# Rwkv and retention blocks with routed experts: all five engines' turn orders replaced, the second block's weight load cut into eight turns

**Profile.** One profiled execution on the slowest core, in us unless ns is written; L12 is line 12 of the kernel. 1 busy time (PEld: TensorE's weight loads), 2 busy tenths in 40 slices (PEclk: granted clock), 3 DMA queues, 4 the chain that ended last, 5 costly groups with the idle time before them and its releaser, 6 DMA issues.

```text
span 730.4 us, 13064 instructions
## 1 busy us (share of the span) xinstructions
PE 597.5 (82%) x4172; PEld 505.0 (69%) x4172; DVE 414.8 (57%) x1166; ACT 351.5 (48%) x669; POOL 377.7 (52%) x396
## 2 busy tenths in 40 slices
PE   3489969998289888798979887999668699987892
PEld 2379968677267777788979886666434269986792
DVE  5744227797859963635056023879998896342002
ACT  2345656773158455554766554331111124665461
POOL 0467877432376337766775777124000276367762
PEclk9999989999599999998999998999799799999996
DMA  8295124001213012242231231000201012114313
GB/s 335 73 337 70 38 68 92 30 27 48 77 48 41 22 51 73 82 74 43 75 115 38 53 111 50 10 16 25 58 0 29 14 48 45 51 38 120 73 48 105
DMA packets 45120, 50.20 MB, mean 69 GB/s; under 512 B 14456, under 2 KB 36344, under 8 KB 45056
## 3 DMA queue, kind: packets, MB, share of 16 engines
q0 software_dynamic: 11776, 24.14, 14.3%
q1 hardware_dynamic: 33280, 25.23, 10.9%
HBM read 32.04 MB, written 17.29 MB: 68 GB/s over the span
## 4 chain that ended last, share of the span: by engine, by line
PE 48%; POOL 17%; DVE 14%; issue 10%; DMA 7%; ACT 3%; SPq 0%; ACTq 0%; DVEq 0%; POOLq 0%
PE bank L598 12%; POOL xs L1041 10%; PE bank L578 10%; POOL tokens_out L1051 7%; PE bank L585 6%; PE bank L677 5%; DMA xs<-tokens_in,idx_in 5%; PE bank L705 4%; PE bank L524 2%; PE bank L559 2%; DVE zT L1184 1%; PE bank L504 1%; ACT mixer L761 1%; PE bank L514 1%; DVE mixer L1321 1%
## 5 line engine op out<-in xcount | busy, mean ns | idle before, releaser
L1051 POOL DMA_INDIRECT tokens_out<-ys,idx_out x184 | 190.2, 1034 | 172.8 <-ACT ys L872 126.9
L1041 POOL DMA_INDIRECT xs<-tokens_in,idx_in x184 | 179.4, 975 | 161.2 <-DVE owner L1200 84.6
L598 PE MATMUL bank<-w,hT 128*128 x1288 | 180.9, 284 | 15.7 <-ACT ys L872 10.2
L598 PEld LDWEIGHTS bank<-w,hT 128*128 128x128 f32 x1288 | 164.1, 196 | 32.9 <-issue 31.6
L804 ACT ACTIVATE w_up<-w 128x728 f32 (+1 forms) x184 | 130.7, 718 | 106.2 <-PE bank L578 63.0
L578 PE MATMUL bank<-xT_kept,w_up 128*128 128x128 f32 x1104 | 155.9, 292 | 4.4 <-DVE hT L1220 2.3
L578 PEld LDWEIGHTS bank<-xT_kept,w_up 128*128 128x128 f32 x1104 | 145.3, 206 | 12.4 <-issue 6.7
L1220 DVE TENSOR_TENSOR hT<-gate,bank 128x384 f32<-128x384 f32 x92 | 50.7, 551 | 101.4 <-PE bank L578 71.0
L1236 DVE SCALAR_TENSOR_TENSOR x<-yg,cw,x 128x128 f32<-128x128 f32 x128 | 37.2, 339 | 116.2 <-DMA yg<-tokens_out 116.1
L585 PE MATMUL bank<-xT_kept,w_up 128*128 128x128 f32 x736 | 98.7, 284 | 0.7 <-issue 0.7
L585 PEld LDWEIGHTS bank<-xT_kept,w_up 128*128 128x128 f32 x736 | 91.6, 197 | 7.9 <-issue 7.1
(11 more groups left out here) (167 smaller groups left out, 631.1 us busy)
## 6 DMA issues: line engine op xcount, KB each, us to landing
yg<-tokens_out SPq DMA_DIRECT2D x64, 128.0 KB, 2.5
w<-in_w SPq DMA_DIRECT2D x8, 536.0 KB, 8.5
w<-in_w SPq DMA_DIRECT2D x8, 512.0 KB, 9.3
xs<-tokens_in,idx_in POOLq DMA_INDIRECT x184, 2.8
tokens_out<-ys,idx_out POOLq DMA_INDIRECT x184, 2.3
tokens_in<-xn SPq DMA_DIRECT2D x8, 256.0 KB, 6.6
tokens_in<-xn SPq DMA_DIRECT2D x8, 254.0 KB, 2.6
out<-x SPq DMA_DIRECT2D x8, 128.0 KB
```

What stands on the lines that cost most here:

```text
L598: last = mm(y, hT[0:n_f, n % 2, c * P:(c + 1) * P], w_of(k, e, WD[k] + c * P, P, n_f), start=(c == 0), stop=(k == 0 and c == CH[k] - 1))
L1041: pool.indirect_dma_start(xs[:, j % RING, :], None, xn_dram[KIND[f]][b], tile_rows(idx_in, b, j))\
L1051: pool.indirect_dma_start(ys_dram[b], tile_rows(idx_out, b, j), ys[:, j % RING, :], None)\
```

**Starting point.**

| what | value |
|---|---|
| median of three runs | 732.11 us |
| profiled execution | 732.31 us, span 730.4 us |
| TensorE busy (matmul) | 597.5 us, 82% |
| VectorE busy | 414.8 us, 57% |
| GpSimd busy | 377.7 us, 52% |
| ScalarE busy | 351.5 us, 48% |
| gather, L1041, x184 | 975 ns each |
| scatter, L1051, x184 | 1034 ns each |
| chain that ended last | PE 48%, POOL 17%, DVE 14%, issue 10%, DMA 7% |

**Computes.**

```python
x = x + 0.5 * ffn0(norm(x))       # pass f = 0
x = x + rwkv(norm(x))             # 1: token mixing, a scan over the 1,024 tokens
x = x + 0.5 * ffn0(norm(x))       # 2
x = x + 0.5 * ffn1(norm(x))       # 3
x = x + retention(norm(x))        # 4: 16 heads of 8, decayed attention
x = x + 0.5 * ffn1(norm(x))       # 5

# ffn0: 8 experts, top 2, weights by softmax; 128 -> 344 -> 128
h = silu(xt @ Wg[e]) * (xt @ Wu[e]);  y = h @ Wd[e]
# ffn1: 8 experts, top 2; 128 -> 512 -> 128, with biases; the router has a hidden layer
h = silu(xt @ we1[e] + be1[e]);  y = xt + sum of w[n, e] * (h @ we2[e] + be2[e])
```

**Patch.** The turn strings of all five engines are new; no generator takes other steps than before, but `later_loads`, in which the weight load of the second block is eight steps and not one. All of the new strings are shown for SyncE, GpSimd and VectorE; of TensorE's, the lines around the pass (3, 1) and the beginning of (5, 0); ScalarE's is left out.

```diff
--- before.py
+++ after.py
@@ -85,42 +85,41 @@
 
 TURNS = {
     "sp":
-        "e b a d a2 b2 c5 a6 b4 c b2 a6 c b6 a4 b4 a2 b2 a4 d4 b4 e4",
+        "b a e a2 b2 d c13 a4 c a2 b6 a6 c b6 a4 b4 a2 b2 a4 d4 b4 e4",
     "pe":
...
-        "b2 d b2 a b2 d b2 a d b d b2 a b2 a b2 d b d a b a b2 d b2 d b2 d b2 d b9 c8 b c2 b c5 b c2 b c2 b c2 b6 c2 "
-        "b c2 b c5 b c2 b c3 e2 a c e c2 d c e c a c2 e c2 d c2 a c2 d c a2 c e d c d a2 d c2 d c a c a e d a d2 a c "
...
+        "d b2 a b2 a b2 d b d a b a b2 d b2 a b2 d b2 a b2 d b2 d b e d b a2 b a d2 b2 d b d b12 c10 b c2 b c2 e c a "
+        "e c2 a e c2 a2 c2 e c2 d c2 a c2 e d c e a c2 d c2 a c2 d c d a c a c2 e c2 d c2 a c2 d c2 a c2 d c d a c a "
...
     "pool":
-        "f b g e a d c a c12 e c11 e5 d4 e4 a e a e a e6 d5 b e5 d14 f23 c23 e18 d3 e2 d e3 d4 f2 d3 f2 d4 f2 d3 f2 "
-        "d5 f6 c8 f6 c f c f2 c2 g c4 e2 c4 e2 c2 e2 c e8 d3 e2 d3 e2 d2 e2 d e2 d2 e d3 f2 d f2 d3 f2 d2 f2 d2 f2 d "
-        "f13 c20 e2 c3 e16 d4 e2 d2 e2 d e d16 f23",
+        "c e a f a c10 e2 c3 e2 c3 e2 c2 e2 c5 b2 a e a e a e10 g d2 e3 d8 f2 d4 f2 d4 f2 d6 f17 c10 e2 c6 e2 c e2 c3 "
+        "e4 c3 e12 d e d22 f12 c4 f2 c f2 c2 f2 c f2 c f3 c g c e2 c2 e2 c e2 c e2 c2 e2 c5 e2 c e11 d10 f4 d5 f2 d3 "
+        "f2 d5 f15 c18 e2 c5 e21 d16 f2 d7 f21",
     "dve":
-        "g f c e b d a b8 g b5 e b5 c b c b2 c8 a c3 a c2 a c a c a c a c2 a c a12 f a3 d a5 b3 a b2 a b a b2 a b2 a "
-        "b a b4 a b a b3 a b2 a b2 a b2 a b2 a b a b2 a b2 a b3 a b5 a b8 a b5 c b c b2 c8 a c5 a2 c3 a c3 a c2 a c2 "
-        "a c2 a c2 a c2 a c a c a c6 a c3 a c2 a c4 a c2 a c a c a c a c2 a c a6 b4 a b a b2 a b2 a b2 a b4 a3 b3 a b "
-        "a b a b2 a b3 a7 c15 f c10 b76 c10 b c5 b9 c b c2 b c b c2 b c b2 c b c3 b c3 b c3 b c11 b c b c2 b2 c b c b "
-        "c b c2 b c b2 c54 b10 c10",
+        "b g f a d c e b8 d b5 e b5 c b c b2 c7 a c4 a7 c3 a c a g a6 c a c f c2 a7 b3 a b3 a b a b2 a b2 a b4 a2 b4 "
+        "a b2 a b2 a b3 a b a b a b2 a b a b a b a b5 a b3 a b3 a b4 a2 b6 c2 b2 c5 a c3 a c2 a c3 a c2 a c a c4 a c2 "
+        "a c2 a c a c a c2 a c a c a c a c5 a c3 a c3 a c4 a2 c3 a c a c a c3 a b2 a b3 a b2 a b a b3 a b4 a3 b2 a b "
+        "a b a b a b2 a b3 a9 c15 f c10 b96 c10 b c6 b3 c2 b c b c2 b c b3 c84 b10 c10",
 }
 
 
@@ -406,9 +405,8 @@
 
         @block.sync
         def _(sp):
-            def load_w(k):
-                for e in range(E):
-                    sp.dma_start(w_all[k][:, e * WIDE[k]:(e + 1) * WIDE[k]], (w0_in, w1_in)[k][e]).then_inc(ld_w[k], 16)
+            def load_w(k, e):
+                sp.dma_start(w_all[k][:, e * WIDE[k]:(e + 1) * WIDE[k]], (w0_in, w1_in)[k][e]).then_inc(ld_w[k], 16)
 
             def rows(b):
 
@@ -441,7 +439,9 @@
                 yield
                 sp.dma_start(bias_raw[:, :], bias_in[:, F1:F1 + P]).then_inc(ld_bias, 16)
                 yield
-                load_w(1)
+                for e in range(E):
+                    load_w(1, e)
+                    yield
                 for i in range(2):
                     sp.dma_start(gn[:, i:i + 1], gn_in[0:1, i * P:(i + 1) * P].rearrange("a b -> b a")).then_inc(ld_ret, 16)
                 sp.dma_start(scale[:, 0:1], decay_in[0:1, 0:1].to_broadcast([P, 1])).then_inc(ld_ret, 16)
@@ -470,7 +470,8 @@
             sp.dma_start(const[:, :], const_in).then_inc(ld_const, 16)
             sp.dma_start(colv[:, :], cols_in).then_inc(ld_const, 16)
             sp.dma_start(bconst_raw[:, 0:B_SEL], bconst_in[:, 0:B_SEL]).then_inc(ld_bconst, 16)
-            load_w(0)
+            for e in range(E):
+                load_w(0, e)
             sp.dma_start(bconst_raw[:, B_SEL:NBC], bconst_in[:, B_SEL:NBC]).then_inc(ld_sel, 16)
             sp.dma_start(x[:, NT:2 * NT, :], x_in[:, NT:2 * NT, :]).then_inc(ld_x1, 16)
             weave(TURNS["sp"], rows(0), rows(1), later_loads(), results(0), results(1))
```

**Forecast.** TensorE was taken to set the time in most stages (busy 597.5 of 730.4 us), so only its idle time could be won: 10 us before pass (5, 0), 2 at 180 to 200 us, 2 on GpSimd; 732.1 - 14 = 718 us, range 704 to 732.

**Outcome.** Faster: a run takes 3.1% less time than it did.

The new kernel takes 707.7 us (median of 4 runs, 707.15 to 708.71); the kernel before took 731.6 us (727.64 to 732.35) beside it. The ratio is 0.9687, with a 95% interval of 0.9655 to 0.9719: 23.9 us less, against 14 us forecast. The span of the profiled execution is 706.0 us. TensorE is busy 586.5 us of it (597.5 before), VectorE 418.3, ScalarE 352.9 and GpSimd 381.3 us: the steps are the same.

What follows compares the result with a forecast made beforehand.

Steps and rivals of the forecast that it cites:

- The postponed steps of batch row 1: Before pass (5, 0): 29 retention steps move behind its start, winning half of TensorE's 20.2 us idle, the largest term, 10 us.
- The way to the other side: Moved retention steps wait behind projections, pass (5, 1) comes 23 us later: 745 us; slower by over 1% given 0.12.
- GpSimd: Scatters mixed among gathers in GpSimd's order: perhaps 2 us more gained.
- the gap at 180 to 200 us: TensorE idles 14.6 us there, on a routing chain that keeps its length; given 2 us.
- The weight load: Its turns stand in one run, so the transfer order stays and only the small bias row comes earlier; gives nothing.

**Why the prediction was right, and which steps of it were wrong.**

The kernel went from 731.6 to 707.7 us; forecast were 718 us and a range of 704 to 732, so direction and range held. That was luck in good part: the sum of 14 us was too small, and its largest term, 10 us, stood on steps that won no time by themselves.

**The main cause.** The chain of batch row 0 (its add after the pass (3, 0), norm, retention, routing for (5, 0)) comes earlier. Its retention is done at 503.5 us and not at 534.7. Two parts of the new orders make that, and with the rest of the new orders in place each is worth about 15 us.

The first part is the orders of the passes up to (3, 1), with which batch row 0's add after (3, 0) begins 26.4 us earlier. These are the first rows of batch row 0's add in VectorE's timeline; in brackets is the idle time before and what ended it. The kernel before, then the new one:

```profile
433.75 0.88 DVE L1236 SCALAR_TENSOR_TENSOR x<-yg,cw,x 128x128 f32<-128x128 f32 x3 [31.83 <-DMA yg<-tokens_out]
```

```profile
407.35 0.88 DVE L1237 SCALAR_TENSOR_TENSOR x<-yg,cw,x 128x128 f32<-128x128 f32 x3 [7.85 <-DMA yg<-tokens_out]
```

Two kernels show what this is worth. Both have the new orders behind (3, 1), and the ten steps told of below stand there too. The one with the old orders up to the end of (3, 1) took 738.4 us, the one with the new ones (SyncE's and the loads with them) 722.7 us. That is 15.7 us; the add begins 24.9 us earlier, the retention of batch row 0 ends 13.5 us earlier, the owners of (5, 0) and (5, 1) 13.6 and 13.7 us.

The second part is ten steps of that retention which TensorE takes inside the pass (3, 1) and no longer behind it. With them alone put back the kernel took 722.7 us, 15.0 us more than the new one; the retention ends 15.6 us later, the owners of (5, 0) and (5, 1) 15.2 and 16.1 us. The ten are the matmuls for the last two of the sixteen trios of product, scan, product and for what follows them in the retention. VectorE's timeline shows that the loss is waiting for them. The kernel with the ten steps put back:

```profile
495.61 0.69 DVE L1393 TENSOR_TENSOR mixer<-mixer,bank 128x512 f32<-128x512 f32 x1 [12.61 <-PE bank L678]
...
508.06 0.29 DVE L1408 TENSOR_SCALAR mixer<-bank 128x128 f32<-128x128 f32 x1 [7.07 <-PE bank L713]
...
513.78 0.75 DVE L1416 SCALAR_TENSOR_TENSOR mixer<-bank,gn,mixer 128x512 f32<-128x512 f32 x1 [2.23 <-PE bank L722]
```

and the same three instructions of the new kernel:

```profile
482.86 0.68 DVE L1393 TENSOR_TENSOR mixer<-mixer,bank 128x512 f32<-128x512 f32 x1
...
493.31 0.29 DVE L1408 TENSOR_SCALAR mixer<-bank 128x128 f32<-128x128 f32 x1 [5.04 <-PE bank L713]
...
498.12 0.75 DVE L1416 SCALAR_TENSOR_TENSOR mixer<-bank,gn,mixer 128x512 f32<-128x512 f32 x1 [1.32 <-PE bank L722]
```

VectorE stands for 12.6 us until TensorE is through with the pass (3, 1) and hands over the first projection, and waits 2.0 and 0.9 us longer than in the new kernel at the two next places: 15.5 us of waiting, against 15.6 us by which the retention ends later. I had expected 5 to 10 us, from five trios' worth of VectorE's work, 13.3 us; that work was the wrong thing to count. Two trios move, and what counts is the wait.

The two parts need each other. Under the old orders of the first passes the same trios begin 27.5 us later and run at the same pace until 515 us, past the end of (3, 1) at 508 us, and VectorE has no wait for TensorE ahead of the last two. That the ten steps would win nothing there is argued from this; no run had them with the old first passes. I had read the order strings for what was postponed and had not asked what was drawn ahead. VectorE's own string, in which b76 became b96 at this place, isn't enough for it: the kernel of 738.4 us has that change too.

**The postponed steps of batch row 1.** The prediction said that 29 retention steps of batch row 1 leave the gap before the pass (5, 0), and gave them 10 us, half of TensorE's idle time there. They did leave it, and the owners of (5, 0) came 44.7 us earlier. But the owners of (5, 1), on which the last pass hangs, gained nothing by it. With the new orders only up to the end of the pass (3, 1) and the old ones behind, the steps are in the gap again, and the owners of (5, 1) come at 632.1 us, against 632.6 in the new kernel. VectorE's work was moved, and the time between the two routings grew from 70 to 100 us. With GpSimd's old order for the last two passes in both, the kernel took 718.4 us with the steps postponed and 721.6 us without: 3.2 us, which the intervals (0.9797 to 0.9891 and 0.9865 to 0.9922) don't clear. This step failed: idle time of TensorE in a gap was taken for time that can be won, while the end hung on the chain of retention and routing that runs through VectorE and TensorE alternately.

**The way to the other side.** The prediction named it: each moved step waits behind a projection in TensorE's fixed order, and batch row 1's routing ends later, for 745 us. It is real. The new orders put behind the old pass (3, 1), with the ten steps behind it too, took 738.4 us, ratio 1.0113 [1.0067, 1.0158] to the kernel before; owners of (5, 0) 15.9 us earlier, of (5, 1) 15.2 us later. The new kernel escapes it because batch row 0's chain starts earlier and no longer waits for the end of the pass (3, 1).

**GpSimd.** It was given 2 us. Its old order for the last two passes in the new kernel costs 10.7 us (718.4 us). The last pass runs at GpSimd's pace: in the new kernel its 46 calls take 61.2 us from the first gather, 1.33 us each, of which GpSimd waits only about 3 us for other engines. GpSimd takes its calls in order, and in the old order it stands at the first gather of (5, 1), which waits for the owners, with results ready behind it. The timeline of GpSimd, with the old order for the last two passes in the new kernel:

```profile
620.59 0.97 POOL L1052 DMA_INDIRECT tokens_out<-ys,idx_out  x1 [0.30 <-issue]
631.82 0.98 POOL L1042 DMA_INDIRECT xs<-tokens_in,idx_in  x1 [10.27 <-DVE owner L1201]
...
636.89 1.00 POOL L1052 DMA_INDIRECT tokens_out<-ys,idx_out  x1 [0.30 <-issue]
638.20 0.98 POOL L1052 DMA_INDIRECT tokens_out<-ys,idx_out  x1 [0.30 <-issue]
```

and of the new kernel:

```profile
628.71 1.20 POOL L1052 DMA_INDIRECT tokens_out<-ys,idx_out  x1 [0.80 <-ACT ys L873]
630.21 1.04 POOL L1052 DMA_INDIRECT tokens_out<-ys,idx_out  x1 [0.30 <-ACT ys L873]
631.55 1.10 POOL L1052 DMA_INDIRECT tokens_out<-ys,idx_out  x1 [0.30 <-issue]
633.14 0.98 POOL L1042 DMA_INDIRECT xs<-tokens_in,idx_in  x1 [0.49 <-DVE owner L1201]
```

With its old order GpSimd idles 10.3 us and then has scatters to do among the gathers; in the new kernel the last scatter of (5, 0) ends 0.5 us before the first gather of (5, 1). Those five scatters alone, put back, made it 712.2 us, 4.5 us more; what the other 6.2 us are wasn't told apart. TensorE ran slower there too: its busy time for the 414 matmuls from the first gather of (5, 1) on was 51.3 us in the new kernel (granted clock 0.92), 53.9 us with the five scatters put back (0.88) and 55.7 us with the whole old order (0.86). The Trainium skill, page "PSUM — Partial Sum Buffer", section "Engine vs sequencer instructions", has the queues of ScalarE, VectorE and GpSimd as strict FIFO; the 10.27 us beside ready results agrees with it.

In the kernel before, the order alone wasn't to blame: the results of (5, 0) were copied only at 660.4 us, 13.2 us after the owners of (5, 1), so that 51 calls stood before the end, 68.1 us from the first gather. Here the postponed steps have their use: with them (5, 0) is copied at 630.1 us; with the old orders behind (3, 1) it is copied at 645.3 us, 13.2 us after the owners of (5, 1) again. So the two parts pay together: the steps let the pass end in time, and GpSimd's order uses it. This is argued from the marks; no run had GpSimd's new order without the postponed steps.

**The first six passes.** 2 us were given for the gap at 180 to 200 us, and nothing for anything else ahead of (3, 1). TensorE's idle time in that gap fell from 14.6 to 11.6 us and the owners of the pass (2, 0) came 5.1 us earlier. The lead then grew: batch row 0's add after (2, 0) began 11.7 us earlier, the owners of (3, 0) came 14.2 us earlier, the add after (3, 0) began 26.4 us earlier. This term was mis-sized: the two kernels told of under the main cause give these orders 15.7 us. Which engine's order in which pass makes it wasn't tested.

**The weight load.** It was given nothing, because its turns stand in one run. SyncE's list of transfers is that of before, but for the small bias row, which now goes ahead of ten transfers that it followed; nothing is spread. No run timed this alone.

**The sum.** By the medians the way from 731.6 to 707.7 us is: the new orders behind (3, 1) alone + 6.8 (738.4), the new orders up to the end of (3, 1), but for the ten steps, - 15.7 (722.7), the ten steps - 15.0 (707.7). In another sequence the parts have other sizes: the new orders up to the end of (3, 1), ten steps included, give 10.0 us alone (721.6), and those behind it then give 13.9 us. The late orders cost 6.8 us or win 13.9 us by what stands ahead of them, so no part has a size of its own. The median of the kernel before, run beside each group of kernels, was 731.6, 730.8 and 731.9 us, so the parts are good to about 1 us.

**What to carry to other kernels.**

When work moves between stages, look for the mark that the last stage waits for (here one instruction that writes the owners) and ask whether that mark moves; a gap that closes on TensorE proves nothing if the same chain only stretches behind it. In an engine's fixed order, look for the place where the longest chain waits for a matmul that stands behind other work: ten steps drawn ahead into the pass (3, 1) were worth 15 us, because they took away waits of 15.5 us, and 29 steps of the other chain put off moved that mark by nothing. Read the whole order for what comes earlier, not only the stage that looks idle: the early passes gave as much as the ten steps. Value a part of a new order with the other parts in place as well as alone, since the same late orders cost 6.8 us or won 13.9 us. And an engine that runs in order should have its ready work placed ahead of the first call that waits for something late.

**What was not expected of the hardware.**

GpSimd's indirect calls keep nearly one pace, whatever they do: mostly 0.95 to 1.0 us busy and 0.30 us between two, for gathers as for scatters. The Trainium skill, page "Perfetto Trace Analysis", section "What 'DMA-bound' means", says that such slices on the issuing engine's track are the making of descriptors, not the moving of data. The trace fits that: the call is busy for 1.0 us, and the data land 2.9 us (gather) and 2.2 us (scatter) after the issue, so a count of calls gives a floor of a pass, by an estimate from these numbers 46 x 1.28 = 59 us; the last pass took 61.2 us.
